# A first layer's batch statistics from a Gram matrix, and bisection with four passes of seven probes

## The edit

The sums for the inner batch norm are no longer taken from the hidden values. In steps 42 to 105 of the tridiagonalisation TensorE aggregates the batches in 32 pairs (even steps), ScalarE copies each pair beside a column of ones, and TensorE adds up the 128x129 Gram matrix (odd steps). In steps 106 to 123 the Gram matrix is multiplied by W1 and reduced, and GpSimd makes scale and offset in fourteen single operations. The first layer's first two loops become one: aggregate, W1, ReLU with the scale, W2, sums of the result; `H` no longer holds the hidden values. The count's place is behind group 6, and the `wy` products are slipped in at other groups. The bisection has four passes of seven probes in place of three of fifteen.

```diff
-PROBES = 15
-PASSES = 3
+PROBES = 7
+PASSES = 4
...
-COUNTED = B // TPG
+COUNTED = 6
+PIECES = B // 2
+PIECE0 = 42
+PARAM0 = PIECE0 + 2 * PIECES
...
# GpSimd, in the step loop
+                if k == PARAM0 + 2:
+                    pool.wait_ge(a0["times_copied"], 1)
+                    pool.wait_ge(s_mat, 2 * 16)
+                    gp.tensor_tensor(prod_w, turned_w, mat[:, 0:E], ALU.mult).then_inc(a0["product"], 1)
+                if k > PARAM0 + 3:
+                    first_scale(k - PARAM0 - 4)
                 pool.wait_ge(s_sum, k + 1)
...
# ScalarE, in the step loop
                 a.activation(WB[:, k + 2:N], bank[1][:, k + 2:N], ACT.Square, accum_out=cw(SIG)).then_inc(s_sum, 1)
+                c_ = (k - PIECE0 - 1) // 2
+                if PIECE0 < k < PARAM0 and k == PIECE0 + 1 + 2 * c_:
+                    act.wait_ge(a0["rows"], c_ + 1)
...
+                    a.activation(yrow[c_ % 2][:, :, 0:D], bank[3 + c_ % 2][:, 0:2 * D].rearrange("p (b c) -> p b c", c=D),
+                                 ACT.Copy).then_inc(a0["rows_copied"], 1)
+                if k == PARAM0:
+                    act.wait_ge(a0["gram"], PIECES)
+                    a.activation(square, bank[7][:, 0:D + 1], ACT.Copy).then_inc(a0["gram_copied"], 1)
...
# ScalarE, the merged loop
+            agg_copy(0)
             act.wait_ge(a0["scaled"], 1)
             for s in range(G + 1):
                 if s < G:
-                    g = s
+                    if s >= 2:
+                        act.wait_ge(c0["mm"], s - 1)
                     for j in range(NC0):
-                        a.activation(hid(g, j), hid(g, j), ACT.Relu, scale=bnp[:, j:j + 1], bias=bnp[:, 2 + j:3 + j]
-                                     ).then_inc(c0["relu"], 1)
+                        act.wait_ge(a0["hid"], NC0 * s + j + 1)
+                        a.activation(hidden[s % 2][j], bank[5 + j][:, :], ACT.Relu, scale=bnp[:, j:j + 1],
+                                     bias=bnp[:, NC0 + j:NC0 + j + 1]).then_inc(c0["relu"], 1)
+                if s + 1 < G:
+                    agg_copy(s + 1)
...
# TensorE, in the step loop
                 spread(bank[6][:, J], V[:, k:k + 1], A[:, J]).then_inc(s_pr, 1)
                 edges(k)
+                if PIECE0 <= k < PARAM0:
+                    c_ = (k - PIECE0) // 2
...
+                    if k == PIECE0 + 2 * c_:
+                        if c_ >= 2:
+                            pe.wait_ge(a0["rows_copied"], c_ - 1)
+                        t.matmul(bank[3 + c_ % 2][:, 0:2 * D], AhT[:, :], X[:, 2 * c_ * D:2 * (c_ + 1) * D],
+                                 start=True, stop=True).then_inc(a0["rows"], 1)
+                    else:
+                        pe.wait_ge(a0["rows_copied"], c_ + 1)
+                        for i in range(2):
+                            ins = t.matmul(bank[7][:, 0:D + 1], yrow[c_ % 2][:, i, 0:D], yrow[c_ % 2][:, i, :],
+                                           start=(c_ == 0 and i == 0), stop=(c_ == PIECES - 1 and i == 1))
+                        ins.then_inc(a0["gram"], 1)
...
# TensorE, the merged loop
+            agg(0)
             for s in range(G + 1):
                 if s < G:
...
+                    pe.wait_ge(a0["agg_copied"], s + 1)
+                    for j in range(NC0):
+                        if s:
+                            pe.wait_ge(c0["relu"], NC0 * (s - 1) + j + 1)
+                        t.matmul(bank[5 + j][:, :], mat[:, j * 128:(j + 1) * 128], buf[0][s % 2][:, :],
+                                 start=True, stop=True).then_inc(a0["hid"], 1)
+                if s + 1 < G:
+                    agg(s + 1)
                 if s:
                     g = s - 1
...
+                    pe.wait_ge(c0["relu"], NC0 * (g + 1))
+                    if g:
+                        pe.wait_ge(c0["squared"], g)
...
+                        ins = t.matmul(bank[7][:, :], mat[:, MAT["w2a"] + j * 128:MAT["w2a"] + (j + 1) * 128],
+                                       hidden[g % 2][j], start=(j == 0), stop=(j == NC0 - 1))
+                    ins.then_inc(c0["mm"], 1)
+                    if g in WY_B:
+                        wy_hop(WY_B[g])
...
                 if s == COUNTED:
                     ask()
                     t.matmul(bank[0][:, 0:1], scr[:, :], ones[:, 0:1], start=True, stop=True).then_inc(s_pe, 1)
```

More of the change, by code:

```diff
@@ L52 @@
 NUDGE = 1e-10
[L53 to L56, removed]
+WY_B = {7: 0, 9: 1, 11: 2, 13: 3}
+WY_GAP = range(4, 7)
+WY_D = {0: 7, 1: 8, 3: 9, 4: 10, 6: 11, 7: 12, 9: 13, 10: 14, 12: 15}
 assert N == 2 ** LEVELS
@@ L162, in build @@
         BTn = [wide[1][:, k * N:(k + 1) * N] for k in range(LEVELS)]
-        sum0, sq0 = sb("sum0", NC0, G), sb("sq0", NC0, G)
         sum1, sq1 = sb("sum1", G), sb("sq1", G)
@@ L179, in build @@
         perm = HT[:, E:3 * E].rearrange("p (c e) -> p c e", c=2)
+        yrow = [HT[:, 4 * E + h * 2 * (D + 1):4 * E + (h + 1) * 2 * (D + 1)].rearrange("p (b c) -> p b c", c=D + 1)
+                for h in range(2)]
+        square = HT[:, 7 * E:7 * E + D + 1]
+        turned_w, prod_w = HT[:, 8 * E:9 * E], HT[:, 9 * E:10 * E]
+        hidden = [[HT[:, 10 * E + (2 * h + j) * GW:10 * E + (2 * h + j + 1) * GW] for j in range(NC0)] for h in range(2)]
         seg = sb("seg", E)
@@ L201, in build @@
         ratio = OT[:, ((RUN + 1) * 2 + RUN + 5) * LANE:][:, 0:LANE]
-        small4 = [OT[:, ((RUN + 1) * 2 + RUN + 6) * LANE:][:, k * 64:k * 64 + 60] for k in range(4)]
+        small4 = [OT[:, ((RUN + 1) * 2 + RUN + 6) * LANE:][:, k * 64:k * 64 + 4 * PROBES] for k in range(4)]
         changes = OT[:, LANE:LANE + RUN * LANE]
@@ L236, in stage_sems @@
             return {n: sem(f"{prefix}_{n}") for n in names.split()}
-        a0 = stage_sems("l0a", "agg agg_copied hid hid_copied centre squared summed step scaled")
+        a0 = stage_sems("l0a", "ones rows rows_copied gram gram_copied times times_copied product moments moments_copied "
+                              "agg agg_copied hid step scaled")
         c0 = stage_sems("l0c", "relu mm copied centre squared summed scaled")
@@ L387, in _, with l0_link @@
                     allow_small_or_imprecise_dtypes=True).then_inc(s_const, 1)
+            gp.memset(half[:, :], -0.5).then_inc(a0["step"], 1)
+            l0_steps = [1]
+            for h in range(2):
+                gp.memset(yrow[h][:, :, D:D + 1], 1.0).then_inc(a0["ones"], 1)
+            def l0_link(ins):
+                l0_steps[0] += 1
+                ins.then_inc(a0["step"], 1)
+                pool.wait_ge(a0["step"], l0_steps[0])
+            lin_mean, lin_sq = tot[:, 0:NC0], tot[:, NC0:2 * NC0]
@@ new lines, in _, with first_scale @@
+            t0, t1, bias1 = bnp[:, 8:10], bnp[:, 10:12], col[:, COL["b1a"]:COL["b1a"] + NC0]
+            scale1, off1 = bnp[:, 0:NC0], bnp[:, NC0:2 * NC0]
+            def first_scale(k):
+                if k == 0:
+                    pool.wait_ge(a0["moments_copied"], 1)
+                    l0_link(gp.tensor_scalar(lin_mean, lin_mean, 1.0 / (B * N), None, ALU.mult))
+                if k == 1:
+                    l0_link(gp.tensor_tensor(t1, lin_mean, lin_mean, ALU.mult))
+                if k == 2:
+                    l0_link(gp.tensor_scalar(lin_sq, lin_sq, 1.0 / (B * N), EPS, ALU.mult, ALU.add))
+                if k == 3:
+                    l0_link(gp.tensor_tensor(lin_sq, lin_sq, t1, ALU.subtract))
+                if k == 4:
+                    l0_link(gp.tensor_tensor(t0, lin_sq, half[:, 0:NC0], ALU.pow))
+                if k == 5:
+                    l0_link(gp.tensor_tensor(t1, t0, t0, ALU.mult))
+                if k == 6:
+                    l0_link(gp.tensor_tensor(t1, t1, lin_sq, ALU.mult))
+                if k == 7:
+                    l0_link(gp.tensor_scalar(t1, t1, -0.5, 1.5, ALU.mult, ALU.add))
+                if k == 8:
+                    l0_link(gp.tensor_tensor(t0, t0, t1, ALU.mult))
+                if k == 9:
+                    l0_link(gp.tensor_tensor(scale1, col[:, COL["g1a"]:COL["g1a"] + NC0], t0, ALU.mult))
+                if k == 10:
+                    l0_link(gp.tensor_tensor(lin_mean, lin_mean, bias1, ALU.add))
+                if k == 11:
+                    l0_link(gp.tensor_tensor(t1, bias1, lin_mean, ALU.subtract))
+                if k == 12:
+                    l0_link(gp.tensor_tensor(t1, t1, scale1, ALU.mult))
+                if k == 13:
+                    gp.tensor_tensor(off1, col[:, COL["be1a"]:COL["be1a"] + NC0], t1, ALU.add).then_inc(a0["scaled"], 1)
@@ L435, in _ @@
             gp.tensor_tensor(VTn, V, mt[:, :], ALU.mult).then_inc(wy["scaled"], 1)
-            gp.memset(half[:, :], -0.5).then_inc(a0["step"], 1)
-            l0_steps = [1]
             pool.wait_ge(wy["copied"], 1)
@@ L440, in _ @@
                 gp.tensor_tensor(BTn[j], NTn, level_mask[j], ALU.mult).then_inc(wy["scaled"], 1)
[L442 to L446, removed]
             def batch_scale(k, width, gamma, beta):
@@ L467, in _ @@
```

(99 more changed lines are left out.)

## What the kernel has to compute

```python
def L0(features, A, W1, b1, g1, be1, W2, b2, g2, be2):      # features (64, 128, 128), W1 (256, 128)
    A_norm = A + eye(n)
    dinv = rsqrt(deg(A_norm))
    A_hat = A_norm * dinv[:, None] * dinv[None, :]
    x = einsum('nm,bmd->bnd', A_hat, features).reshape(-1, d)
    h = relu(batchnorm(x @ W1.T + b1, g1, be1))             # mean and variance over all 8192 rows
    return batchnorm(h @ W2.T + b2, g2, be2)
def L1(features, A, W1, b1, W2, b2):
    L = diag(deg) - A;  L_norm = d_inv_sqrt[:, None] * L * d_inv_sqrt[None, :]
    _, U = eigh(L_norm)                                     # 128 x 128
    ...
```

## Baseline

| what | value |
| --- | --- |
| time, median of 3 runs | 1193.22 us (1192.99 to 1194.65) |
| profiled execution, its own time | 1195.62 us |
| its span | 1193.9 us |
| busy: TensorE, VectorE, ScalarE, GpSimd | 86%, 75%, 51%, 22% |
| tridiagonalisation ends (last update of A) | 376.7 us |
| first, second and third bisection pass begin | 385.5, 432, 470 us |
| VectorE busy from 420 to 440 us | 16.67 us |
| chain of waits, by engine | TensorE 52%, VectorE 32%, ScalarE 8% |

### One profiled run, no edit

The page is one execution under the profiler, slowest core; times in us unless marked ns, Lnnn a source line. Parts: engine busy times, 40 slices in busy tenths (PEclk is TensorE's granted clock), DMA queues, the critical chain, the costliest instruction groups (busy, mean ns, idle before and its releaser), DMA issues.

```text
span 1193.9 us, 17786 instructions
## 1 busy us (share of the span) xinstructions
PE 1024.5 (86%) x4559; PEld 768.8 (64%) x4559; DVE 890.3 (75%) x3856; ACT 613.0 (51%) x1931; POOL 259.0 (22%) x796
## 2 busy tenths in 40 slices
PE   5888777777778867596799999999999999999996
PEld 3666666666666533275688988778744445668885
DVE  6999988888888989999687565876544435455776
ACT  2433333333334979674784331215696546556555
POOL 6444444444443120200000000000000000000396
PEclk9999999999999989898799999999999999999998
DMA  5000000000000000000100000000000000000013
GB/s 170 1 1 1 2 1 2 2 1 2 1 1 1 1 1 1 0 2 1 71 2 1 1 1 1 1 1 1 1 0 1 1 0 1 1 1 0 2 52 90
DMA packets 11670, 12.50 MB, mean 10 GB/s; under 512 B 688, under 2 KB 9136, under 8 KB 11312
## 3 DMA queue, kind: packets, MB, share of 16 engines
q1 hardware_dynamic: 11568, 11.37, 3.2%
HBM read 7.17 MB, written 4.19 MB: 10 GB/s over the span
## 4 chain that ended last, share of the span: by engine, by line
PE 52%; DVE 32%; ACT 8%; issue 6%; POOL 1%; DVEq 1%; ACTq 0%; POOLq 0%
PE bank L1988 13%; PE bank L1996 9%; PE bank L1612 6%; DVE RT L557 4%; DVE sm L557 3%; PE bank L1860 2%; PE bank L1847 2%; ACT OT L1555 2%; DVE sm L747 2%; PE bank L1898 2%; PE bank L1886 2%; DVE scr L552 2%; ACT H L1384 2%; PE bank L1933 1%; PE bank L1836 1%
## 5 line engine op out<-in xcount | busy, mean ns | idle before, releaser
L1612 PE MATMUL bank<-RT 128*128 128x128 f32 (+62 forms) x504 | 173.0, 441 | 77.2 <-DVE RT L557 74.4
L1612 PEld LDWEIGHTS bank<-RT 128*128 128x128 f32 x504 | 126.7, 311 | 126.0 <-DVE RT L557 123.8
L1988 PE MATMUL bank<-H,wih_sb 128*128 128x256 f32 (+2 forms) x624 | 203.0, 474 | 2.1 <-ACT OT L1555 2.1
L1555 ACT ACTIVATE OT<-bank,bsum 128x256 f32<-128x256 f32 (+2 forms) x312 | 150.7, 566 | 92.6 <-PE bank L1996 77.2
L1988 PEld LDWEIGHTS bank<-H,wih_sb 128*128 128x128 f32 x624 | 117.3, 190 | 79.2 <-issue 49.0
L1341 ACT ACTIVATE colw<-buf,mt 128x1 f32<-128x1 f32 x126 | 37.1, 294 | 177.3 <-POOL mt L432 177.3
L495 POOL TENSOR_TENSOR lnt<-stx 128x16 f32<-128x16 f32 x3 | 1.0, 337 | 548.6 <-DVE stx L1257 548.6
L1996 PE MATMUL bank<-OT,whh_sb 128*128 128x256 f32 (+2 forms) x384 | 113.8, 439 | 3.7 <-DVE OT L1246 3.7
L1996 PEld LDWEIGHTS bank<-OT,whh_sb 128*128 128x128 f32 x384 | 72.0, 190 | 39.1 <-issue 13.6
L1612 PE MATMUL bank<-RT,buf 128*128 128x127 f32 (+62 forms) x252 | 84.7, 434 | 0.5 <-DVE buf L557 0.4
L1234 DVE TENSOR_TENSOR OT<-OT 128x256 f32<-128x256 f32 (+2 forms) x48 | 23.8, 496 | 73.3 <-ACT OT L1555 73.3
(11 more groups left out here) (504 smaller groups left out, 2472.9 us busy)
## 6 DMA issues: line engine op xcount, KB each, us to landing
out<-X SPq DMA_DIRECT2D x16, 256.0 KB, 2.3
wih_sb<-wih SPq DMA_DIRECT2D x1, 1024.0 KB, 5.0
whh_sb<-whh SPq DMA_DIRECT2D x1, 1024.0 KB, 7.1
mat<-mats SPq DMA_DIRECT2D x1, 704.0 KB, 4.7
adj_sb<-adj SPq DMA_DIRECT2D x1, 64.0 KB, 2.0
adjT_sb<-adj_t SPq DMA_DIRECT2D x1, 64.0 KB, 1.9
X<-x SPq DMA_DIRECT2D x4, 0.5 KB, 10.4
col<-cols SPq DMA_DIRECT2D x1, 23.0 KB, 1.8
```

Source lines behind the costliest of these rows:

```text
L1555: ins = a.activation(cut(to, w), cut(gate_bank(w, h, j), w), GATE_FN[j], bias=bsum[:, 4 * (w - 1) + j:4 * (w - 1) + j + 1])
L1612: return t.matmul(dst, column.to_broadcast([N, N]), sel, start=True, stop=True)
L1988: ins = t.matmul(cut(gate_bank(w, h, j), w), wih_sb[:, w - 1, j * D:(j + 1) * D], x_in, start=(w < SKIPS or i == 0 or j in (0, 2)), stop=( ...
```

## Timing with the edit

The edit saved 0.63% of the run time.

The changed kernel takes 1186.61 us (median of 4 runs, 1185.19 to 1187.06) against 1193.74 us before: a ratio of 0.9937 with a 95% interval of 0.9921 to 0.9953, or 7.1 us less.

What follows compares the result with a forecast made beforehand. Serial chains were taken as the bound: the 126 tridiagonalisation steps, then VectorE's bisection. 1193.2 + 15 - 19 = 1189, with the fixed wait perhaps giving a little more, so 1188 us; range 1175 to 1201 us.

Steps and rivals of the forecast that it cites:

- The addition: Tridiagonalisation: 14 us for extra TensorE products in 64 steps plus 1 us for ScalarE's copies and GpSimd's scalars, 15 us.
- the saving: Bisection: four shorter passes 100 instead of 114 us, 2 us in the grid comparison, 2 to 3 us of waiting; 19 us.
- The added steps: 64 tridiagonalisation steps: extra product behind TensorE's last matmul; 0.25 us from 3.21 against 2.96 us, taken as 0.22, 14 us.
- the dearer case: Gram steps, with four weight loads each, and row steps pay 0.45 us; tridiagonalisation costs 29 us, time ends near 1203 us.
- The narrower steps: Later tridiagonalisation steps are narrower and may hide somewhat more of the extra product, so 0.22 instead of 0.25 us.
- ScalarE and GpSimd: Tridiagonalisation: copies on ScalarE and scalars on GpSimd fall into idle time there; 1 us for them.
- The pass: Bisection: a seven-probe pass takes about 25 instead of 38.1 us, from 1.02 ns an element; four take 100 instead of 114.
- the first pass's comparison with the grid: First bisection pass on VectorE: saves 2 us more in its comparison with the grid.
- The wait for the count: End of first bisection pass: VectorE's wait for TensorE, 2 to 3 us, should go with the count behind group six.
- The merged first layer: First layer: frees ScalarE and TensorE time that isn't on the path, as VectorE's refinement rounds follow anyway; counted as nothing.

## Afterwards

### Why the prediction was right

The forecast was 1188 us, as 15 us added to the tridiagonalisation and 19 us taken from the bisection. The time is 1186.6 us. The mechanism holds: a price on the chain of steps, a saving on VectorE's chain behind it, and the first layer beside both. The sizes hold less well. The addition was 11.9 us; the saving was 19.2 us, but several of its terms were off and made up for each other, so that its sum came so close is in part luck. The 1.4 us that are left are less than what one fall of TensorE's clock costs (last section).

**The main cause.** The gain is the bisection's. A pass of seven probes took 24.8 us where one of fifteen took 38.1 us, and the first pass, which also compares with the grid and waits for TensorE's count across partitions, took 29.2 instead of 46.5 us. With the new passes and an earlier count alone, the rest of the kernel left as it was, it took 1174.5 us, 19.0 us less than before. The Gram matrix and the merged first layer took back 12 us of that: alone, with the old passes, they made the kernel slower, 1201.9 us.

**The added steps: right in kind, too large in size.** The forecast read the price from one old step with a 128x256 product, 0.25 us, and took 0.22 us for each of 64 steps, 14 us. Measured are 11.3 us, 0.18 us a step, and it made no difference whether a step held the 128x256 product or two Gram products of 128x129 (0.18 us in the mean for both); the dearer case that the forecast allowed for, 0.45 us a step, did not come. With the products in four steps instead of 64, the steps went back to their old length and the kernel took 1175.2 us. The forecast was also wrong that the kernel before has only one such step. There are six, and the last of them, with its 128x256 product at 115.20 us, took 3.00 us beside 2.91 and 2.99 us in the two steps behind it. One step was too few to read a price from.

**The narrower steps do not hide more; this step of the reasoning failed.** The forecast said that later, narrower steps would hide more of the extra product. They hid less: the price was 0.14 us a step over steps 42 to 61 and 0.20 us over steps 86 to 105. The step without an extra product shortens as the matrix shrinks, to 2.71 us at step 102; the extra product does not shrink, and the step that holds it stays near 3.0 us (2.95 us at step 102). What has to fit is the idle time of TensorE between its last matmul and the next column, and the extra product overran it by about 0.2 us.

**ScalarE and GpSimd: about the size, not for the reason.** Their copies and scalar operations were put at 1 us. The steps behind the 64 took 1.2 us more, but 1.0 us of that lies in the three steps 106 to 108, in which TensorE multiplies the Gram matrix by W1 and reduces it, with ScalarE's copies and one 256-column product of GpSimd between; the forecast has no term for these products, and which of them costs the time was not tried. The steps behind, with GpSimd's fourteen single operations, took 0.2 us more in all. The steps ahead of the 64 were 0.6 us shorter, which brings the sum to 11.9 us; with the bisection's change alone, which leaves all steps as they were, they were 0.4 us shorter too, so most of this is a spread between executions.

**The pass: right.** From the growth of 1.02 ns an element the forecast had 25 us for a pass; it was 24.8 us. Four times 24.8 in place of three times 38.1 us is 15 us, where the forecast had 14, and the first pass's comparison with the grid gave 2.2 us, where it had 2. Seen along the chain, three later passes of seven probes replace two of fifteen for 1.8 us less; nearly all of the gain lies in the first pass.

**The wait for the count: this step failed.** The forecast let 2 to 3 us of waiting go because the count was placed behind group six. VectorE still waited 2.40 us, against 2.86 us, since its shorter pass ended while TensorE was in the group ahead of the count. Placed one group earlier, the wait was 0.68 us.

**What made up for it was not forecast.** In the kernel before, GpSimd's seven masked products ran from 396.07 to 401.83 us, and fifteen-probe operations of VectorE beside them took up to 0.91 us instead of 0.65. Up to the same operation, the old first pass took 1.5 us longer than the next one. In the changed kernel the products come later, and its first pass and the next one agree to 0.1 us.

**The merged first layer: nothing at the end, right.** In the kernel before the first layer's third loop had been storing since 511 us when VectorE first read its rows at 540 us. The changed kernel's last store ended 20 us sooner, at 525.4 us, and ScalarE's scaling of the rows behind it still waited 2.1 us for VectorE, as before. With the bisection's change alone VectorE's refinement rounds came 21 us sooner, and even then the scaling waited 2.1 us for VectorE and not for the first layer.

### What to carry to other kernels

When a change joins a saving on the critical engine with a restructuring of another engine's work, price the two apart and run each alone: here one gave 19.0 us and the other took 12 of them back, and the joint result, 7.1 us faster, hid that. Filling an engine's gaps in a serial recurrence is free only if the filler is out of the way when the next step's input is ready; here it was not, by about 0.2 us a step. Read that gap in the narrowest step, since the step shrinks and the filler doesn't. A product that answers another engine's question should stand in the queue where that engine asks, to within one group of work.

### What the runs showed of the hardware that was not expected

**GpSimd stands still under VectorE's long operations.** In the kernel before, GpSimd's scale for the second batch norm fell into the last fifteen-probe pass. VectorE's and GpSimd's timelines:

```profile
496.46 2.17 DVE L884 TENSOR_TENSOR OT<-OT 128x1920 f32<-128x1920 f32 x1
...
496.76 1.92 POOL L454 TENSOR_TENSOR tot<-tot 128x1 f32<-128x1 f32 x1
...
498.67 2.16 DVE L885 TENSOR_TENSOR OT<-OT 128x1920 f32<-128x1920 f32 x1
...
498.76 2.12 POOL L455 TENSOR_TENSOR tot<-tot 128x1 f32<-128x1 f32 x1
```

With the bisection's change alone the same two GpSimd operations met no such operation:

```profile
493.67 0.19 POOL L454 TENSOR_TENSOR tot<-tot 128x1 f32<-128x1 f32 x1
493.94 0.19 POOL L455 TENSOR_TENSOR tot<-tot 128x1 f32<-128x1 f32 x1
```

An operation of one element in a partition took 1.92 and 2.12 us instead of 0.19 us, and ended within 0.05 us of VectorE's. The chain of thirteen operations took 9.9 us there and 4.0 us here, the one for the first batch norm 8.4 and 4.65 us. Together they are 9.6 us shorter, and the unmerged first layer ended 9.5 us sooner once the bisection was cut, though its own operations were left as they were; no run tried this by itself. The Trainium skill, page "SBUF — State Buffer", section "SBUF: two separate sides", says that VectorE's second port pair is shared with GpSimd as an exclusive lock, and that a VectorE operation with two SBUF inputs that starts first holds it for its whole length against a GpSimd operation that reads SBUF. The trace agrees: both of VectorE's operations have two SBUF inputs and start first, by 0.30 and 0.09 us, and GpSimd's ends lie at theirs.

**One idle stretch, two clocks.** At one place, near 690 us in the kernel before, TensorE waits 2.86 us for VectorE in each of the six kernels. In the kernel before the granted clock then fell to 0.50, the 1.2 GHz level; columns are the stretch, its length, busy time and count of TensorE, its weight loads, VectorE, ScalarE, GpSimd, then the clock:

```profile
688.00:690.00 2.00, 0.15 (x1) 0.00 (x0) 0.69 (x1) 1.79 (x3) 0.00 (x0) 1.00 0.00 0
690.00:692.00 2.00, 0.99 (x5) 0.92 (x6) 1.97 (x4) 0.57 (x1) 0.00 (x0) 1.00 0.00 0
692.00:694.00 2.00, 2.00 (x7) 1.54 (x6) 1.93 (x7) 0.42 (x1) 0.00 (x0) 0.50 0.00 0
```

In the profiled execution with the bisection's change alone it did not:

```profile
667.00:669.00 2.00, 0.26 (x2) 0.00 (x0) 0.59 (x1) 1.69 (x3) 0.00 (x0) 1.00 0.00 0
669.00:671.00 2.00, 0.88 (x4) 0.84 (x5) 1.97 (x4) 0.68 (x1) 0.00 (x0) 1.00 0.01 4
671.00:673.00 2.00, 2.00 (x16) 1.82 (x15) 1.93 (x7) 0.77 (x2) 0.00 (x0) 1.00 0.00 0
```

From the first matmul behind the wait to the same later one it took 5.69 us with the fall and 4.02 us without, so a fall costs about 1.7 us here. A second such place lies near 800 us. The clock falls elsewhere too, but from the refinement rounds' first reciprocal to the wait near 690 us every kernel takes 180.3 to 180.8 us, so those falls make no difference between them. At the two places the profiled executions had two falls in the kernel before, two with the count one group earlier, one each in the changed kernel, with the first layer alone and with the Gram products in four steps, and none with the bisection alone, whose execution was also the shortest of its four, 1171.5 us against 1174.4 to 1174.6. This fits the 1.3 us that the earlier count won and lost, and the 1.6 us by which the two profiled spans differ beyond the 7.5 us. What decides between the two clocks in the same idle stretch was not tried.
